# Next block's normalisation in a block's first units, sigmoids by tanh, last block's steps in smaller pieces: causal attention with a linear memory, and a gated feed-forward, on eight cores

## The chip, the cores and the metric

The kernel runs on one Trainium2 chip, on all 8 cores with no exchange between them. The metric is the device time of the slowest core in microseconds. Each execution is listed with the span of each core and the TensorE clock that it was granted.

## The reference

Input x is 2 x 2048 tokens of 256 channels; W_k2 is scaled by 64. In short:

```python
def attn(x):                       # 16 heads of 16 channels, scale 1/4; v is x itself
    q, k = split(x @ W_attn)
    y = causal_softmax(q @ k.T * scale) @ v
    e = v[1:] - y[:-1]             # next token's value less this token's output
    qa = -leaky_relu(-q[1:] * scale, 0.02)
    ka = sigmoid(0.02 * (x[:-1] @ W_k2) * scale)
    y2 = tril(qa @ ka.T) @ e       # linear, no softmax; shifted by one token
    return (y + y2) @ W_proj

def ffn(x):                        # 256 -> 768 -> 256, integer weights / 127
    return (silu(x @ wg.T) * (x @ wu.T)) @ wd.T

x = x + layernorm(attn(layernorm(x)))
x = x + layernorm(ffn(layernorm(x)))
```

## The kernel before

Each core owns 512 tokens and computes attention over a window of 2048 tokens that ends with them, padded in front where the sequence is shorter. `valid` is 0 on the padding. The window is worked through in stretches: three blocks of 512 queries (blocks 0 to 2) and the own block in two halves of 256 (stretches 3 and 4; both belong to block 3). Stretch times head group (four heads) gives the groups q = 0 to 19: groups 0 to 3 are block 0, 4 to 7 block 1, 8 to 11 block 2, 12 to 15 the first own half, 16 to 19 the second. A group is a chain of units. A unit is one chunk of 128 keys for 512 queries, or two chunks for 256 queries. Groups of block 0, 1, 2 have 4, 8, 12 units, groups 12 to 15 have 7, groups 16 to 19 have 8. "14.5" is unit 5 of group 14 (the first is 14.0).

In a unit TensorE makes the scores of two heads (L982), the weighted sum of the unit two before (`values`, L999, LAG = 2), the scores of the other two heads (L982), and then the steps that the schedule puts behind this unit. ScalarE takes the exponentials of the two halves (L575) and then its share of the steps. GpSimd sets the weights of later keys to zero on the diagonal (L507). The next scores of a half wait for the exponential that read the last ones. A weighted sum waits for both exponentials and, on the diagonal, for the masks.

The order of everything else is written out by hand in `schedule()` (L95 to L143): a list of steps, each with the unit that it stands behind. Within one unit the steps come in the order in which the list is written. Every engine goes through the same list and does its own share. An engine works in its order: what stands behind a wait waits too. The steps that matter here:

- L(n, 0 to 2): normalisation of block n on VectorE: moments; reciprocal root in twelve small instructions; the product (L657). It ends in xn_block, which SP stores to DRAM (L360).
- X: transposes of xn_block (TensorE L1069, ScalarE copy L593), and GpSimd's copy of the values. S, with s as its first half: projections q and k (L1040), split into fp16 parts and stored. B: a bound on the scores. K, V: parts of ka and qa.
- F, with f as its first half: x @ W_k2 (L1049) and the sigmoid. In block 0 ScalarE does Sigmoid. In blocks 1 to 3 it does Exp of the negative (L613), GpSimd adds one (L486), VectorE takes the reciprocal (L917, step R) and GpSimd multiplies by `valid` (L498, step R).
- T(q): transposes of the copied o_ps (L1083) and the division by the sum on VectorE; then GpSimd makes e = v_next - y (L516). v_next is loaded by SP (L407): rows shifted by one token, so that the last comes from the next block, and the load waits until that block's xn is stored. The copy of o_ps of group q - 1 (L771, `o_evac`) stands in VectorE's order ahead of the steps of unit 2 of group q.
- G, M: sums of ka times e for the state (L1092), added or made to chunk states on VectorE (L805 to L813). A(q, c): local products of the linear attention (L1106), masked on VectorE (L930, "am"). Y: states times qa, y, and am times e (L1115, L1117, L1120), copied to z_t (L938).
- For stretch 3, among groups 16 to 19: P (projection, L1029), E(0 to 5) (two normalisations on VectorE), N (transposes, L1130), U(0 to 5) (one sixth of the hidden layer each, L1138), D (down projection, L1147), Z(0 to 2) (last normalisation and the output). silu in U: ScalarE Exp (L625), on VectorE plus one, reciprocal, product, product (L878 to L884), then GpSimd splits h in two fp16 parts (L525, L527).
- For stretch 4 the same steps run behind the last unit, in the tail; there U's silu is ScalarE's Silu, with one VectorE operation behind it.

Steps that TensorE writes take the two PSUM banks of aux_ps in turn, in the order of the list (`bank_of`, `use_of`); small letters use the bank of their capital. A step's first matmul waits until the engines have read the use before the last in its bank. SP has its own order of transfers (L409 to L472).

The heart of it in three lines, TensorE in a unit, and VectorE's place for o_evac:

```python
scores(q, u, 0); values(q, u - LAG); scores(q, u, 1)
for name, args in steps_after(FIRST[q] + u): step(name, args)
if u == LAG and q: o_evac(q - 1)     # VectorE, ahead of its steps of that unit
```

## Time and profile before

| | us |
|---|---|
| three runs, median (lowest to highest) | 422.9 (422.31 to 425.09) |
| the profiled execution, its own time | 424.78 |
| span of its slowest core, core 4 | 423.1 |
| spans of the eight cores | 417.9 to 423.1 |
| TensorE / ScalarE / VectorE / GpSimd busy on core 4 | 381.5 / 304.5 / 176.2 / 110.0 |

The profile is of one execution, on the core that took longest. Places in it are microseconds from the first instruction. A share of busy time is a mean over parts with different limits, so the windows and the timeline are needed to see what ends a wait. TensorE's matmuls are pipelined, so rows overlap, and the distance between two starts says more than a duration.

### The profile page before, as it was taken

Reading aid. Unit: us, or ns where it says so; the run is one execution under the profiler, and the core shown is the slowest. Engines: PE = TensorE matmul, PEld = TensorE weight load, DVE = VectorE, ACT = ScalarE, POOL = GpSimd, SP = SyncE. Lnnn points to the kernel's source line nnn. Section 1 sums busy time; section 2 is a strip of 40 time slices with the busy share of each in tenths; the row PEclk is TensorE's granted clock in tenths of the full one; section 3 lists DMA queues with packets and bytes.
Section 4 is the critical chain, followed back from the end, with each engine's and each line's share of the span. In section 5 each row is a group of like instructions: output and inputs, shape, how many; then the busy total and the mean of one; then the engine's idle time right before and its main releaser. Section 6 shows DMA issues by size and latency. Waiting matters only on the chain.

```text
span 423.1 us, 9000 instructions; the slowest of 8 cores (417.9 to 423.1 us)
## 1 busy us (share of the span) xinstructions
PE 381.5 (90%) x3490; PEld 159.5 (38%) x3490; DVE 176.2 (42%) x469; ACT 304.5 (72%) x372; POOL 110.0 (26%) x203
## 2 busy tenths in 40 slices
PE   7968989987999998999988999999999997997982
PEld 2442334322232432223322244454463543545552
DVE  5680352670323075243623012231216577543645
ACT  1236778884869898988899999889868885592040
POOL 6024344534031344012340304120101122301010
PEclk9986999997999999999999999999999998999998
DMA  6768554011153101124103162320100000000000
GB/s 159 153 195 201 148 153 102 1 51 25 63 138 88 40 0 59 56 75 143 32 26 132 41 155 78 130 46 9 40 8 2 8 2 9 2 26 2 0 2 29
DMA packets 35413, 27.78 MB, mean 66 GB/s; under 512 B 10897, under 2 KB 34578, under 8 KB 35346
## 3 DMA queue, kind: packets, MB, share of 16 engines
q1 hardware_dynamic: 35362, 27.12, 23.6%
q8 instruction: 30, 0.49, 0.5%
q14 instruction: 21, 0.17, 0.2%
HBM read 16.63 MB, written 10.49 MB: 64 GB/s over the span
## 4 chain that ended last, share of the span: by engine, by line
PE 68%; ACT 12%; DVE 9%; issue 8%; POOL 2%; ACTq 0%; DVEq 0%; POOLq 0%
PE o_ps L999 23%; PE s_ps L982 15%; ACT probs L575 9%; PE aux_ps L1040 8%; PE aux_ps L1049 4%; PE s_ps L1205 2%; PE s_ps L1154 2%; PE aux_ps L1083 2%; PE aux_ps L1092 2%; PE aux_ps L1138 2%; PE aux_ps L1147 1%; DVE e_padded L880 1%; PE aux_ps L1115 1%; PE aux_ps L1120 1%; PE o_ps L1029 1%
## 5 line engine op out<-in xcount | busy, mean ns | idle before, releaser
L575 ACT ACTIVATE probs<-s_ps 128x1024 f32<-128x1024 f32 (+3 forms) x312 | 273.5, 930 | 53.9 <-PE s_ps L982 51.2
L999 PE MATMUL o_ps<-probs,v_and_one 128*32 128x256 f32 (+3 forms) x1728 | 153.4, 453 | 4.8 <-POOL probs L507 4.8
L982 PE MATMUL s_ps<-q_stack,k_stack 52*128 52x256 f16 (+3 forms) x864 | 114.1, 309 | 12.2 <-ACT probs L575 10.8
L982 PEld LDWEIGHTS s_ps<-q_stack,k_stack 52*128 52x128 f16 x864 | 33.6, 94 | 145.6 <-ACT probs L575 93.9
L507 POOL TENSOR_SCALAR_AFFINE_SELECT probs<-probs 128x256 f32<-128x256 f32 x128 | 50.6, 407 | 109.9 <-ACT probs L575 108.9
L999 PEld LDWEIGHTS o_ps<-probs,v_and_one 128*32 128x32 f32 x1728 | 40.8, 110 | 46.9 <-issue 27.5
L516 POOL TENSOR_TENSOR e_padded<-v_next,y_padded 128x256 f32<-128x256 f32 (+1 forms) x20 | 12.4, 619 | 108.1 <-DVE y_padded L786 97.7
L1040 PE MATMUL aux_ps<-xn_t,w_all 128*128 128x512 f32 x64 | 36.2, 661 | 0.3 <-ACT xn_t L593 0.2
L683 DVE SCALAR_TENSOR_TENSOR parts_sb<-aux_ps,part_scale,parts_sb 128x512 f16<-128x512 f32 x16 | 12.0, 749 | 48.7 <-ACT parts_sb L600 48.5
L771 DVE COPY o_t<-o_ps 128x512 f32<-128x512 f32 (+1 forms) x20 | 11.6, 581 | 28.0 <-PE o_ps L999 27.6
L917 DVE RECIPROCAL ka_exp<-ka_exp 128x256 f32<-128x256 f32 x12 | 20.4, 1728 | 0.9 <-POOL ka_exp L486 0.8
L498 POOL TENSOR_SCALAR ka_tokens<-ka_exp,valid 128x256 f32<-128x256 f32 x16 | 14.8, 930 | 19.9 <-ACT ka_exp L613 15.9
L778 DVE TENSOR_SCALAR inv_sum<-aux_ps 128x16 f32<-128x16 f32 (+1 forms) x20 | 3.4, 169 | 39.2 <-PE aux_ps L1083 39.0
L1049 PE MATMUL aux_ps<-w_all,xn_t 128*128 128x256 f32 x64 | 18.9, 429 | 0.0
L600 ACT ACTIVATE parts_sb<-aux_ps,part_scale 128x512 f16<-128x512 f32 x16 | 11.0, 687 | 8.0 <-PE aux_ps L1040 7.9
L930 DVE SCALAR_TENSOR_TENSOR local_products<-aux_ps,qa_unscale,before 128x512 f32<-128x512 f32 x16 | 12.0, 748 | 9.9 <-PE aux_ps L1106 9.6
L617 ACT CAST x1n_t_hi<-aux_ps 128x512 f16<-128x512 f32 x2 | 1.2, 582 | 20.4 <-PE aux_ps L1130 20.4
L1049 PEld LDWEIGHTS aux_ps<-w_all,xn_t 128*128 128x128 f32 x64 | 12.2, 207 | 4.2 <-issue 2.7
L1040 PEld LDWEIGHTS aux_ps<-xn_t,w_all 128*128 128x128 f32 x64 | 10.3, 196 | 8.3 <-issue 5.5
L593 ACT COPY xn_t<-aux_ps 128x512 f32<-128x512 f32 x8 | 4.7, 595 | 12.2 <-PE aux_ps L1069 12.2
L486 POOL TENSOR_SCALAR ka_exp<-ka_exp 128x512 f32<-128x512 f32 x6 | 8.9, 1491 | 15.7 <-ACT ka_exp L613 15.7
L1083 PE MATMUL aux_ps<-ident_f,o_t 128*128 128x128 f32 x64 | 11.3, 288 | 1.6 <-DVE o_t L771 1.6
(131 smaller groups left out, 339.6 us busy)
## 6 DMA issues: line engine op xcount, KB each, us to landing
parts_dram<-parts_sb SPq DMA_DIRECT2D x20, 256.0 KB, 2.3
k_stack<-parts_dram SPq DMA_DIRECT2D x16, 192.0 KB, 3.5
q_stack<-parts_dram SPq DMA_DIRECT2D x16, 192.0 KB, 4.0
parts_dram<-parts_sb SPq DMA_DIRECT2D x20, 128.0 KB, 2.5
x_block<-in_x SPq DMA_DIRECT2D x4, 512.0 KB, 6.0
xn_dram<-xn_block SPq DMA_DIRECT2D x4, 512.0 KB, 5.4
v_next<-xn_dram SPq DMA_DIRECT2D x12, 128.0 KB, 2.8
ka_stack<-parts_dram SPq DMA_DIRECT2D x4, 192.0 KB, 3.5
```

The costliest lines, as they stand in the source:

```text
L498: nc.gpsimd.tensor_scalar(kan[:, n % 2, i], kex[:, i], valid[:, tile:tile + 1], None, ALU.mult).then_inc(kan_ready, 1)
L507: nc.gpsimd.affine_select(tile, tile, [[0, 2], [1, P]], ALU.is_ge, fill=no_weight, base=0, channel_multiplier=-1).then_inc(masked, 1)
L516: nc.gpsimd.tensor_tensor(e[:, 0:k, :, 0:D], vnext[:, q % 2, 0:k].rearrange("p i (j d) -> p i j d", d=D), y[:, 0:k, :, 0:D], ALU.subtract) ...
L575: nc.scalar.activation(pr[:, unit % PRING, half, :, t0:t1], s_ps[:, 2 * half:2 * half + 2, t0:t1], ACT.Exp, scale=exp_scale).then_inc(prob ...
L683: last = nc.vector.scalar_tensor_tensor(hi_lo[:, s, 1], src, scale, hi_lo[:, s, 0], ALU.mult, ALU.subtract).then_inc(lo_ready, 1)
L917: nc.vector.reciprocal(kex[:, i], kex[:, i]).then_inc(inverse_ready, 1)
L930: nc.vector.scalar_tensor_tensor(am[:, c], bank.rearrange("p (j t) -> p j t", j=HG), usc[:], before[:].unsqueeze(1).to_broadcast([P, HG, P ...
L982: last = nc.tensor.matmul(s_ps[:, 2 * half + odd, at + t0:at + LEN[q]], ks[of, pair, chunk * P:(chunk + 1) * P], qs[of, pair, OFF[q] + t0: ...
L999: last = nc.tensor.matmul(o_ps[PAD * j:PAD * (j + 1), q % 2, t0:LEN[q]], va[:, chunk, v0:v0 + PAD], pr[:, unit % PRING, j // 2, j % 2, at ...
L1040: last = nc.tensor.matmul(bank, w[:, k, c0:c0 + P], xt[:, k], start=(k == 0), stop=(k == KT - 1), skip_group_check=True)
L1049: last = nc.tensor.matmul(bank[:, i * C:(i + 1) * C], xt[:, k, tok], w[:, k, 0:C], start=(k == 0), stop=(k == KT - 1), skip_group_check=True)
L1083: last = nc.tensor.transpose(bank[:, i * P:(i + 1) * P], ot[:, i * P:(i + 1) * P], idf[:])
```

## The change

The normalisation of blocks 2 and 3 moves into the first three units of block 1's and block 2's first group. Both sigmoids are written as (1 + tanh(x / 2)) / 2: ScalarE does Tanh for every F and U, in the first block and the tail as well; one VectorE operation makes ka ((tanh + 1) times `valid`, which now holds one half), and h is two VectorE operations everywhere. GpSimd's two functions for the sigmoid go. In groups 12 to 18 the A's move into units 0 and 1 of the next group, T, M, Y stand in units 2, 4 and 6, and Y's first four products are a step y of their own in unit 5. P and D are halved in the same way (p, d), E, U and Z stand elsewhere, and the sums of P and D are copied out of their bank before the normalisation (not in the tail). The functions `one_and_exp` and `valid_features` (L482 to L498) are removed with their semaphores.

```diff
-    add(q + 1, [(i, "L", (2, i)) for i in range(3)] + [(4, "X", (2, 0)), (5, "X", (2, 1)), (7, "s", (2, 0))])
+    add(q, [(i, "L", (2, i)) for i in range(3)])
+    add(q + 1, [(4, "X", (2, 0)), (5, "X", (2, 1)), (7, "s", (2, 0))])
...
-    add(q, [(8, "L", (3, 0)), (9, "L", (3, 1)), (10, "L", (3, 2)), (11, "X", (3, 0))])
+    add(q, [(i, "L", (3, i)) for i in range(3)] + [(11, "X", (3, 0))])
...
         elif q < OWN_Q:
             add(q + 1, [(3, "T", (q,)), (6, "G", (q,))])
         else:
-            add(q, [(UNITS[q] - 2 + c, "A", (q, c)) for c in range(CPH)])
-            add(q + 1, [(2, "T", (q,)), (4, "M", (q,)), (5, "Y", (q,))] if q < OWN_Q + NG else [(3, "T", (q,)), (5, "M", (q,)), (6, "Y", (q,))])
+            if q < GROUPS - 1:
+                add(q + 1, [(0, "A", (q, 0)), (1, "A", (q, 1))])
+            else:
+                add(q, [(UNITS[q] - 1, "A", (q, 0)), (UNITS[q] - 1, "A", (q, 1))])
+            add(q + 1, [(2, "T", (q,)), (4, "M", (q,)), (5, "y", (q,)), (6, "Y", (q,))])
     n = NS - 2
     q = OWN_Q + NG
-    add(q, [(6, "P", (n,)), (6, "E", (n, 0))])
-    add(q + 1, [(0, "E", (n, 1)), (1, "E", (n, 2)), (2, "E", (n, 3)), (4, "E", (n, 4)), (5, "E", (n, 5)), (7, "N", (n,))])
-    add(q + 2, [(m + (m > 2), "U", (n, m)) for m in range(NH)])
-    add(q + 3, [(0, "D", (n,)), (0, "Z", (n, 0)), (1, "Z", (n, 1)), (4, "Z", (n, 2))])
+    add(q, [(6, "p", (n,)), (7, "P", (n,)), (7, "E", (n, 0))])
+    add(q + 1, [(u, "E", (n, u + 1)) for u in range(5)] + [(7, "N", (n,))])
+    add(q + 2, [(u, "U", (n, m)) for m, u in enumerate((0, 1, 3, 6, 7))])
+    add(q + 3, [(0, "U", (n, 5)), (1, "d", (n,)), (3, "D", (n,)), (3, "Z", (n, 0)), (4, "Z", (n, 1)), (6, "Z", (n, 2))])
     n = NS - 1
-    add(GROUPS, [(9, "E", (n, i)) for i in range(6)] + [(9, "N", (n,))] + [(9, "U", (n, m)) for m in range(NH)] + [(9, "D", (n,))] + [(9, "Z", (n, i)) for i in range(3)])
+    add(GROUPS, [(9, "E", (n, i)) for i in range(6)] + [(9, "N", (n,))] + [(9, "U", (n, m)) for m in range(NH)] + [(9, "d", (n,)), (9, "D", (n,))] + [(9, "Z", (n, i)) for i in range(3)])
...
-BANKLESS = ("L", "R", "V", "E", "Z", "s", "f")
+BANKLESS = ("L", "R", "V", "E", "Z", "s", "f", "p", "y", "d")
...
-                            func, scale = (ACT.Exp, -MA_SCALE) if n else (ACT.Sigmoid, MA_SCALE)
-                            nc.scalar.activation(kex[:, 2 * c:2 * c + 2], bank.rearrange("p (i c) -> p i c", c=C), func, scale=scale).then_inc(done, 1)
+                            nc.scalar.activation(kex[:, 2 * c:2 * c + 2], bank.rearrange("p (i c) -> p i c", c=C), ACT.Tanh, scale=MA_SCALE / 2).then_inc(done, 1)
...
-                            func, scale = (ACT.Silu, WSCALE) if n == NS - 1 else (ACT.Exp, -WSCALE)
-                            nc.scalar.activation(sg[m % 2], bank[:, 0:HALF], func, scale=scale).then_inc(silu_ready, 1)
+                            nc.scalar.activation(sg[m % 2], bank[:, 0:HALF], ACT.Tanh, scale=WSCALE / 2).then_inc(silu_ready, 1)
...
-                    sums = tail_ps if tail else aux[:, bank_of("P", n)]
+                    sums = token_rows(tail_ps) if tail else [x1[:, i, :] for i in range(CPH)]
                     if part == 0:
                         if tail:
                             dve.wait_ge(a_up, 1)
                         else:
-                            step_up(dve, "P", n)
+                            bank, done, use = taken("P", n)
+                            nc.vector.tensor_copy(x1[:].rearrange("p i c -> p (i c)"), bank).then_inc(done, 1)
+                            dve.wait_ge(done, use)
                         dve.wait_ge(own_in, 16)
-                        moments(token_rows(sums), 0, z)
+                        moments(sums, 0, z)
                     elif part == 1:
...
-                        normed(a, token_rows(sums), 0, z, a_normed)
-                        if not tail:
-                            dve.sem_inc(read[bank_of("P", n)], 1)
...
-                    if n < NS - 1:
-                        nc.vector.tensor_scalar(sg[m % 2], sg[m % 2], 1.0, None, ALU.add).then_inc(silu_chain, 1)
-                        dve.wait_ge(silu_chain, 3 * i + 1)
-                        nc.vector.reciprocal(sg[m % 2], sg[m % 2]).then_inc(silu_chain, 1)
-                        dve.wait_ge(silu_chain, 3 * i + 2)
-                        nc.vector.scalar_tensor_tensor(sg[m % 2], bank[:, 0:HALF], WSCALE, sg[m % 2], ALU.mult, ALU.mult).then_inc(silu_chain, 1)
-                        dve.wait_ge(silu_chain, 3 * i + 3)
-                    nc.vector.scalar_tensor_tensor(h[:, m], bank[:, HALF:], WSCALE / 2, sg[m % 2], ALU.mult, ALU.mult).then_inc(done, 1)
+                    nc.vector.scalar_tensor_tensor(sg[m % 2], sg[m % 2], 1.0, bank[:, 0:HALF], ALU.add, ALU.mult).then_inc(silu_chain, 1)
+                    dve.wait_ge(silu_chain, i + 1)
+                    nc.vector.scalar_tensor_tensor(h[:, m], bank[:, HALF:], WSCALE * WSCALE / 4, sg[m % 2], ALU.mult, ALU.mult).then_inc(done, 1)
...
-                    bank = aux[:, bank_of("D", n)]
+                    tail = n == NS - 1
+                    src = token_rows(aux[:, bank_of("D", n)]) if tail else [a[:, i, :] for i in range(CPH)]
                     if part == 0:
-                        step_up(dve, "D", n)
-                        moments(token_rows(bank), 2, z)
+                        bank, done, use = taken("D", n)
+                        if not tail:
+                            nc.vector.tensor_copy(a[:].rearrange("p i c -> p (i c)"), bank).then_inc(done, 1)
+                            dve.wait_ge(done, use)
+                        moments(src, 2, z)
...
-                    elif name == "R" and args[0]:
+                    elif name == "R":
                         n, i = args
-                        dve.wait_ge(one_ready, 2 * (n - 1) + i // 2 + 1)
-                        nc.vector.reciprocal(kex[:, i], kex[:, i]).then_inc(inverse_ready, 1)
+                        step_read(dve, "F", n, i // 2)
+                        if n == 0:
+                            dve.wait_ge(consts_in, 96)
+                        if n >= 2 and i == 0:
+                            step_up(dve, "G", NG * (n - 1) - 1)
+                        tile = n * TPB + i
+                        nc.vector.tensor_scalar(kan[:, n % 2, i], kex[:, i], 1.0, valid[:, tile:tile + 1], ALU.add, ALU.mult).then_inc(kan_ready, 1)
...
+                def states(bank, q):
+                    pe.wait_ge(gm_ready, q - OWN_Q + 1)
+                    pe.wait_ge(gm_chain, q - OWN_Q + 1)
+                    for c in range(CPH):
+                        tok = slice(c * P, (c + 1) * P)
+                        nc.tensor.matmul(bank[:, tok], gm[:, c].rearrange("p j d -> p (j d)"), qat[:, q % NG // 2, OFF[q] + c * P:OFF[q] + (c + 1) * P],
+                                         start=(c == 0), stop=False, skip_group_check=True)
+                        nc.tensor.matmul(bank[:, tok], y[:, c].rearrange("p j d -> p (j d)"), idf[:], start=False, stop=False, skip_group_check=True)
+                def down(bank, n, ks):
+                    for k in ks:
+                        pe.wait_ge((hl_even, hl_odd)[k % 2], NH // 2 * (n - OWN) + k // 2 + 1)
+                        for i in range(CPH):
+                            for part in (hh, hl):
+                                last = nc.tensor.matmul(bank[:, i * C:(i + 1) * C], part[:, k, i * P:(i + 1) * P], wd[:, k], start=(k == 0 and i == 0 and part is hh),
+                                                        stop=(k == NH - 1 and part is hl), skip_group_check=True)
+                    return last
...
+                    if name == "p":
+                        pe.wait_ge(wp_in, 16 * HG)
+                        project(bank, args[0], range(2))
+                        return
+                    if name == "y":
+                        states(bank, *args)
+                        return
+                    if name == "d":
+                        down(bank, *args, range(NH // 2))
                         return
...
-                        last = project(bank, args[0], range(NG))
+                        last = project(bank, args[0], range(2, NG))
...
-        valid = np.ones(T, np.float32)
+        valid = np.full(T, 0.5, np.float32)
```

## Rows read from the trace of the kernel before

**Rows 1.** The page, head and part 1

```profile
span 423.1 us, 9000 instructions; the slowest of 8 cores (417.9 to 423.1 us)
PE 381.5 (90%) x3490; PEld 159.5 (38%) x3490; DVE 176.2 (42%) x469; ACT 304.5 (72%) x372; POOL 110.0 (26%) x203
```

**Rows 2.** Cores: span and granted clock of core 1

```profile
core 1: 419.6 us, clock 0.989
```

**Rows 3.** Timeline at the start, ScalarE: start, us, engine, line, operation

```profile
30.68 1.28 ACT L575 ACT_TABLE_LOAD   x1
```

**Rows 4.** Groups by line, 83 to 88 us: busy, mean ns, idle before

```profile
L999 PE MATMUL o_ps<-probs,v_and_one 128*32 128x384 f32 (+3 forms) x31 | 3.0, 436 | 1.3 <-POOL probs L507 1.3
```

**Rows 5.** Groups by line and shape, whole span: busy us, mean ns

```profile
L575 ACT ACTIVATE probs<-s_ps 128x1024 f32<-128x1024 f32 x240 | 232.8, 1029 | 32.4 <-PE s_ps L982 30.7
L771 DVE COPY o_t<-o_ps 128x512 f32<-128x512 f32 x12 | 8.2, 686 | 17.2 <-PE o_ps L999 17.0
L825 DVE TENSOR_SCALAR attended<-aux_ps,mv 128x256 f32<-128x256 f32 x6 | 3.0, 538 | 0.1
L825 DVE TENSOR_SCALAR x1n<-x,mv 128x256 f32<-128x256 f32 x4 | 1.5, 408 | 0.1
```

**Rows 6.** Timeline of group 5, three engines; idle before in brackets

```profile
95.35 0.91 SPq L407 DMA_DIRECT2D v_next<-xn_dram  x2
98.54 0.72 POOL L516 TENSOR_TENSOR e_padded<-v_next,y_padded 128x256 f32<-128x256 f32 x1 [10.38 <-ACT xn_t L593]
100.13 1.94 PE L999 MATMUL o_ps<-probs,v_and_one 128*32 128x512 f32 x8 [2.66 <-POOL probs L507]
```

**Rows 7.** Windows (PE, PEld, DVE, ACT, POOL, clock); 5.6-5.7, twins, core 1

```profile
97.88:107.31 9.43, 7.18 (x38) 2.39 (x42) 0.21 (x1) 1.98 (x5) 4.72 (x10) 0.64 0.05 11
137.86:139.53 1.67, 1.67 (x24) 0.84 (x20) 0.17 (x1) 1.19 (x3) 0.92 (x3) 1.00 0.00 0
123.72:126.04 2.32, 2.32 (x18) 0.64 (x20) 0.39 (x2) 0.76 (x2) 1.11 (x3) 1.00 0.22 77
99.16:104.83 5.67, 4.41 (x38) 1.67 (x42) 0.21 (x1) 1.99 (x5) 4.39 (x10) 1.00 0.05 11
```

**Rows 8.** Timeline of 8.11, TensorE

```profile
164.88 0.63 PE L1069 MATMUL aux_ps<-ident_f,xn_block 128*128 128x128 f32 x4 [0.76 <-DVE xn_block L657]
```

**Rows 9.** Windows of groups 14, 17, 18, and 18 on core 1

```profile
270.20:285.22 15.02, 14.41 (x216) 7.02 (x208) 3.83 (x12) 13.35 (x16) 3.39 (x6) 1.00 0.17 33
320.56:337.75 17.19, 16.41 (x236) 7.72 (x228) 10.93 (x44) 15.63 (x18) 2.30 (x6) 1.00 0.02 5
337.75:365.03 27.28, 23.65 (x288) 12.04 (x282) 20.39 (x32) 18.22 (x24) 6.31 (x13) 0.94 0.02 4
335.31:361.37 26.06, 22.19 (x288) 11.76 (x282) 20.42 (x32) 18.20 (x24) 6.32 (x13) 1.00 0.02 5
```

**Rows 10.** Timeline of group 17's beginning, VectorE

```profile
317.98 0.76 DVE L176 BATCH_NORM_STATS2 st<-aux_ps 128x6 f32<-128x256 f32 x2 [2.90 <-PE aux_ps L1029]
319.85 0.75 DVE L930 SCALAR_TENSOR_TENSOR local_products<-aux_ps,qa_unscale,before 128x512 f32<-128x512 f32 x1 [0.83 <-PE aux_ps L1106]
322.92 0.16 DVE L193 SCALAR_TENSOR_TENSOR mv<-nt 128x2 f32<-128x2 f32 x1
324.87 0.41 DVE L771 COPY o_t<-o_ps 128x256 f32<-128x256 f32 x1
```

**Rows 11.** Timeline of group 18, TensorE

```profile
354.94 0.28 PE L1138 MATMUL aux_ps<-x1n_t_hi,w_gate_sb 128*128 128x256 f16 x1 [1.67 <-DVE w_int L884]
```

**Rows 12.** Timeline of the tail, TensorE and VectorE

```profile
406.31 0.27 PE L1138 MATMUL aux_ps<-x1n_t_hi,w_gate_sb 128*128 128x256 f16 x1 [1.59 <-DVE x1n_t_lo L863]
406.42 0.27 PE L1138 MATMUL aux_ps<-x1n_t_lo,w_gate_sb 128*128 128x256 f16 x1
407.86 0.42 DVE L884 SCALAR_TENSOR_TENSOR w_int<-aux_ps,y_padded 128x256 f32<-128x256 f32 x1 [1.69 <-ACT y_padded L625]
412.44 0.28 PE L1147 MATMUL aux_ps<-w_down_sb,ka_tokens 128*128 128x256 f16 x1
```

More of the change, by code:

```diff
@@ L900, in fed @@
                     else:
-                        normed(a, token_rows(bank), 2, z, f_normed)
-                        dve.sem_inc(read[bank_of("D", n)], 1)
+                        normed(a, src, 2, z, f_normed)
                         nc.vector.tensor_tensor(x1n[:], a[:], x1[:], ALU.add).then_inc(out_ready, 1)
@@ L1140, in step @@
                     else:
-                        n, = args
-                        for k in range(NH):
-                            pe.wait_ge((hl_even, hl_odd)[k % 2], NH // 2 * (n - OWN) + k // 2 + 1)
-                            for i in range(CPH):
-                                for part in (hh, hl):
-                                    last = nc.tensor.matmul(bank[:, i * C:(i + 1) * C], part[:, k, i * P:(i + 1) * P], wd[:, k], start=(k == 0 and i == 0 and part is hh),
-                                                            stop=(k == NH - 1 and part is hl), skip_group_check=True)
+                        last = down(bank, *args, range(NH // 2, NH))
                     last.then_inc(up[b], 1)
```

32 lines of the change are left out of this document (4 added, 28 removed).

## Prediction

> **What bounds the kernel now.** I read the page first: TensorE is busy for 90% of a 423.1 us span, ScalarE for 72%, VectorE for 42%, GpSimd for 26% [rows 1]. That leaves TensorE some 42 us of idling and no engine near a second bound, so each edit is priced by one question: does TensorE stop here, or run at half clock, and for whom? The list of cores came next: core 4 is the slowest, core 1 with 419.6 us an undisturbed one [rows 2]. I carry both, since the time is the slowest core's. Then I cut the trace at the first exponential of each unit and looked for units longer than their twins; windows cut at those places give the lengths. Last came the timeline around each long one.
>
> **Start.** ScalarE loads a table at 30.68 for 1.28 us, between block 0's sigmoid and the first exponential, whose scores are already there [rows 3]. With tanh the load goes, if tanh and exp need no reload between them. What is late next are the transposes of block 1, behind its normalisation. I take 1.1 off; the ends are 1.28 and 0.5 (the transposes eat the rest).
>
> **Sigmoid of block 1 off GpSimd.** Between 83 and 88 TensorE waits three times for a mask that queued behind a `valid` product on GpSimd, 1.3 in all [rows 4]. R becomes one VectorE instruction of about 0.41 (the x1n form of L825, 128x256 from SBUF, has 408 ns [rows 5]), four a block, in a queue that here loses the reciprocals. So 1.3 of waits go. ScalarE's own pace catches part of it: 0.9 off, ends 0.4 and 1.3. In blocks 2 and 3 no such wait is in the trace: zero, covered by twelve units of exponentials.
>
> **Next block's normalisation earlier.** At 100.13 TensorE has idled 2.66 us for masks; GpSimd was stuck in e_padded until 98.54, for v_next, whose load is issued only at 95.35 [rows 6], because it reads a row of the next block and so waits for that block's normalised rows in DRAM. The normalisation moves from 5.0–5.2 to 4.0–4.2. Its first two parts then run while VectorE is idle, the third right behind the copy of o_ps, so the store can go near 75 instead of 92 and v_next is there 15 us before it is wanted. What are units 5.6 and 5.7 worth without the stall? Their twins 7.6 (with G) and 6.7 (with an s) take 1.67 and 2.32, together 3.99; on core 4 the two take 9.43, with the clock at 0.64 of full speed, on core 1 at full clock 5.67 [rows 7]. Off: 5.4 on core 4, 1.7 on core 1. For block 3 the same move ends one wait: the transposes at 164.88 stood 0.76 for xn_block, and ScalarE a little longer behind them [rows 8]. 1.0 off, ends 0.7 and 1.1. The queue of SP keeps its order; the stores only come out sooner.
>
> **A, y and Y in groups 12 to 16.** Group 14 takes 15.02 with TensorE busy 14.41 [rows 9]. The 0.61 idle lies in its first two units, which carry no step, while 14.5 carries Y and an A. The change puts the A's into these two and splits Y's matmuls over two units. TensorE's work is the same, so at most 0.6 a group is to be had; I take 0.4 in each of five: 2.0 off, ends 0 and 3.0.
>
> **Group 17: a new wait.** Before, P ends at 317.9, where VectorE's moments begin (0.76 from 317.98, and 0.25); then come am (0.75 at 319.85), the reciprocal root (twelve small instructions, the last at 322.92), normed and x1; the copy of o_ps that T(16) needs starts at 324.87 and takes 0.41: it is done 7.4 after P [rows 10]. T(16) sat in 17.3 and didn't notice. Now three things move together. P ends a unit later, in 16.7. T(16) moves up to 17.2. And between P and the copy stand two am's, not one, and a copy of the bank (0.69, the 512-column L771 [rows 5]), less 0.26 as the two L825 read SBUF at 0.41 and not PSUM at 0.54 [rows 5]. From P's end: first reads 0.1, copy and moments 1.75, am until 2.7, root until 5.3, am until 6.1, normed and x1 until 7.7, o_ps until 8.1. TensorE reaches T(16) two units and the scores and values of a third after P: 2 x 1.9 + 1.65 = 5.45 (a unit of ScalarE's two full exponentials is 2 x 232.8 / 240 = 1.94 [rows 5]). So TensorE, which works in order, stands 2.7 us with the next scores queued behind T, and ScalarE runs dry behind it. About 0.6 of group 17's 0.78 idle (17.19 less 16.41 [rows 9]) goes by the spreading above. Net 2.1 on; the ends are 0.6 off (no wait) and 3.5 on.
>
> The Trainium skill (VectorE: DVE Perf Modes, Rules for kernel authors) says to copy a matmul's output to SBUF first where many operations follow on it. By that rule E(3,0) would come out cheaper; by the rows above it costs 0.69 to save 0.26, so group 17 would be 0.4 shorter without the copy, and the wait 2.3.
>
> **Group 18.** On core 1 it takes 26.06 with TensorE busy 22.19 [rows 9]; the idle time is U waiting for h, as 1.67 at 354.94 [rows 11]. An h of four VectorE operations, one a reciprocal, becomes two of 0.42 [rows 12]. U, the sixth, moves to group 19, about 0.97 (eight matmuls at the 0.11 between the first two at 406.31 and 406.42, and 0.1 around them [rows 12]). TensorE's work becomes 21.2. Left idle: 0.3 for T(17) behind U(3,1)'s h. So 21.5: 4.6 off. Core 4 took 27.28 at 0.94 of full clock [rows 9] and gives the 1.2 back too: 5.8. Ends: 3.5 and 5.
>
> **Group 19.** U(3,5) comes, 0.97. The half step d is put behind A(18,1) in the same unit and, counting banks by the order of the steps, into the same bank, so it waits for am: VectorE is in U(3,5)'s h until then, am takes 0.75, in all 0.9. D itself is as long as before. The moved A's cancel but for 0.1. 2.0 on, ends 1.0 and 2.9.
>
> **Tail.** U to U over one bank is a loop of latency: from U(4,0) at 406.31 to D at 412.44 three rounds, 2.04 each [rows 12]. An h of two operations adds 0.42 and a semaphore to each: 3 x 0.45, of which the last overlaps D's ordered start a little. 1.3 on, ends 0.8 and 1.5. Silu's table load stood beside the wait for the first U and gives nothing.
>
> **Sum.** Core 1: -1.1 -0.9 -1.7 -1.0 -2.0 +2.1 -4.6 +2.0 +1.3 = -5.9, 413.7. Core 4: the same with -5.4 and -5.8, -10.8, 412.3. The slowest core is then one that was quiet before. The 2.66 us idle was followed by half clock on core 4 and not on core 1 [rows 7], so the new 2.7 will be so on some: 0.6 more, 414.3 for the slowest. Around the span lay 1.7 (424.8 less 423.1), which makes 416.0 against 424.8 of the profiled execution. That execution was 1.9 above the median of 422.9; core 4's clock is part of it, and that part is gone, so I give half back: **415.0**.
>
> **Rivals.**
> A. The new waits are not there (VectorE overlaps, or d's bank is free) and the tail hides its second operation. For it: my order of VectorE's queue comes from reading, not from a row. Against: every duration in it is one. 415.0 - 2.7 - 0.9 - 0.6 = 410.8. Chance 0.15.
> B. The stall at 100 stays or a clock loss takes its place: v_next is held by something later than the store, or the 2.7 in group 17 halves the clock on the slowest core for as long as on core 4 at 100 (9.43 against 5.67, 3.8 [rows 7]). 415.0 + 3.8 = 418.8. For it: a wait of that length did it before. Against: of two cores with the same wait, one kept its clock [rows 7]. Chance 0.13, about a third of it still faster.
> C. Slower than before: tanh and exp do not share a table, and each tanh puts two loads of 1.28 [rows 3] into ScalarE's stream. The place is each F and each U among the exponentials, 12 of them; ScalarE has about 0.4 free there, so 2.1 each: 25 on, some 440. It decides from the fifth such place on. For it: the trace shows no tanh, and it shows a load between sigmoid and exp. Against: it shows none between exp and the copies. Chance 0.05.
> The Trainium skill (ScalarE: Activation LUTs, Table sets: the hidden batching unit) lists tanh in exp's set, so that going from one to the other needs no load; by that rule C falls and the start's 1.1 is sure.
>
> The forecast itself has 0.67. A measurement of this kernel tells about 1% from no change: faster than 418.7 has 0.67 + 0.15 + 0.04 = 0.86, within 1% 0.08, slower 0.06. The range takes in A (410.8, a little less for larger savings in groups 12 to 16) and B (418.8): 410.0 to 419.5.
>
> **What would show it.** One table load in all and no gap before the first exponential; units 5.6 and 5.7 near 4.0 on every core; no mask behind ka_tokens; groups 14 and 15 near 14.6; TensorE waiting for o_t at T(16) for 2 to 3 us; U never waiting over 0.5 for h in group 18; a wait for am ahead of L1147 in 19.1; the tail's three rounds near 2.5. I am wrong if there are loads beside tanh, if T(16) doesn't wait, or if the savings before group 12 are under 3 us on core 1.

## The result, and the profile after

The changed kernel takes 418.1 us (median of 4 runs, 417.54 to 419.06) against 422.7 before (median of 4); the ratio is 0.9861, 95% interval 0.9822 to 0.990. It is faster by 1.4%. The forecast of 415.0 was 3.1 too low; the time lies in its range and beside the 418.8 of rival B. The profiled execution took 417.71. Ratios here and below leave out executions in which the cores of one die ran at a lower granted clock and the time was some per cent longer. The first parts of the page of the slowest core, to be read beside [rows 1]:

```profile
span 415.9 us, 8975 instructions; the slowest of 8 cores (411.4 to 416.0 us)
PE 377.3 (91%) x3490; PEld 158.6 (38%) x3490; DVE 150.4 (36%) x469; ACT 301.8 (73%) x369; POOL 87.2 (21%) x181
```

VectorE is busy 26 us less and GpSimd 23 us less, TensorE 4 us less: most of what was taken off was never on the path. Two rows of the view of the cores, core 1 beside [rows 2]:

```profile
core 1: 413.8 us, clock 0.981
core 4: 411.4 us, clock 0.991
```

Core 4, the slowest before, is now the fastest. Next the windows of core 1, cut at the first exponential of a unit as in [rows 7] and [rows 9] (length, then busy time and count of PE, PEld, DVE, ACT, POOL, then the granted clock, the share of the DMA engines and GB/s): units 4.2 and 4.3, units 5.6 and 5.7, groups 14, 17 and 18, and units 19.0 to 19.6.

```profile
69.17:77.69 8.52, 6.51 (x36) 2.11 (x39) 4.65 (x22) 4.09 (x4) 0.00 (x0) 0.80 0.18 63
97.01:100.94 3.93, 3.93 (x38) 1.49 (x34) 0.21 (x1) 1.98 (x5) 2.67 (x6) 1.00 0.00 0
261.94:276.56 14.62, 14.34 (x212) 7.10 (x212) 3.82 (x12) 13.46 (x15) 3.39 (x6) 1.00 0.16 35
311.26:331.75 20.49, 18.20 (x244) 8.63 (x247) 11.51 (x48) 16.04 (x17) 1.52 (x4) 0.92 0.02 5
331.75:352.55 20.80, 20.24 (x268) 10.71 (x261) 7.76 (x19) 17.70 (x22) 5.56 (x13) 1.00 0.02 5
352.55:371.37 18.82, 17.97 (x240) 9.77 (x243) 8.64 (x31) 14.31 (x16) 3.70 (x9) 1.00 0.01 2
```

Units 5.6 and 5.7 are the 3.93 that was forecast, and so they are on every core; group 14 fell from 15.02 to 14.62, group 18 from 26.06 to 20.80 with TensorE idle for 0.56. Three windows are longer than before: the last one with 18.82 against 16.98, where 2.0 more was forecast; group 17 with 20.49 against 17.2; and the first one. Units 4.2 and 4.3, and then 19.0 to 19.6, in the trace of before, core 1:

```profile
74.11:79.05 4.94, 4.94 (x36) 1.81 (x38) 0.79 (x3) 3.99 (x5) 1.34 (x1) 1.00 0.00 0
361.37:378.35 16.98, 16.43 (x224) 8.44 (x216) 8.26 (x31) 13.44 (x15) 2.96 (x7) 1.00 0.05 16
```

Units 4.2 and 4.3 took 4.94 on every core, at full clock and without idling; now they take 8.52 at 0.80 of full clock on core 1, and 6.6 to 9.5 over the eight. That stretch was not in the prediction as a cost.

**The miss, in the timeline.** VectorE around the beginning of group 4, TensorE's next product of F(1,1), and L(3,0) in group 8 (start, duration, then the instruction; idle before it in brackets), core 1 of the changed kernel:

```profile
65.57 1.41 DVE L180 BATCH_NORM_STATS2 st<-x_block 128x6 f32<-128x256 f32 x4 [0.75 <-issue]
67.01 0.31 DVE L184 BATCH_NORM_AGGREGATE mv<-st 128x2 f32<-128x6 f32 x3
69.71 0.18 DVE L184 BATCH_NORM_AGGREGATE mv<-st 128x2 f32<-128x6 f32 x1 [2.39 <-issue]
72.20 0.21 DVE L773 COPY state<-aux_ps 64x64 f32<-64x64 f32 x1
72.46 1.13 PE L1053 MATMUL aux_ps<-w_all,xn_t 128*128 128x256 f32 x4 [2.01 <-DVE state L773]
136.50 1.41 DVE L180 BATCH_NORM_STATS2 st<-x_block 128x6 f32<-128x256 f32 x4 [3.29 <-issue]
```

At 67.3 VectorE has done four moments and three of four aggregates of L(2,0). The fourth, which waits for nothing new, starts at 69.71, after a pause of 2.39 that the trace puts down to "issue". Then come the twelve instructions of the root, L(2,1), and only at 72.20 the copy of G(2)'s sums. TensorE has needed their bank since 70.45 for f(1,1) and stands 2.01 (1.6 to 3.0 over the cores); then it works at half clock (1.2 of 2.4 GHz) for 3.4 us on six of the eight cores. In group 8 a pause of 3.29 stands ahead of L(3,0), where nobody waits for VectorE.

**Group 17** (VectorE, and TensorE's T(16)), beside [rows 10]:

```profile
310.93 0.69 DVE L823 COPY x<-aux_ps 128x512 f32<-128x512 f32 x1 [5.04 <-PE aux_ps L1014]
315.73 0.75 DVE L915 SCALAR_TENSOR_TENSOR local_products<-aux_ps,qa_unscale,before 128x512 f32<-128x512 f32 x1
316.40 0.73 DVE L806 TENSOR_SCALAR attended<-x,mv 128x256 f32<-128x256 f32 x2
317.16 0.69 DVE L831 TENSOR_TENSOR x<-x_own,attended 128x512 f32<-128x512 f32 x1
317.77 0.42 DVE L752 COPY o_t<-o_ps 128x256 f32<-128x256 f32 x1
318.33 0.41 PE L1097 MATMUL aux_ps<-ident_f,o_t 128*128 128x128 f32 x2 [2.03 <-DVE o_t L752]
```

The bank is copied at 310.93, the second am stands in front of normed and x1, and the copy of o_ps ends at 318.18, 7.3 behind P's end at 310.8. TensorE was there at 316.30, 5.5 behind P as worked out, and has waited 2.03. It is the predicted queue, in the predicted order; its work had been summed to 8.1, so the wait to 2.7. Seven cores then ran 3.4 us at half clock: group 17 takes 20.5 on them and 19.3 on core 4, which kept its clock.

**Groups 18, 19 and the tail**, TensorE on core 1, beside [rows 11] and [rows 12]:

```profile
338.67 0.41 PE L1097 MATMUL aux_ps<-ident_f,o_t 128*128 128x128 f32 x2 [0.54 <-DVE o_t L752]
357.55 0.28 PE L1043 MATMUL aux_ps<-w_down_sb,ka_tokens 128*128 128x256 f16 x1 [0.85 <-DVE local_products L915]
395.66 0.27 PE L1144 MATMUL aux_ps<-x1n_t_hi,w_gate_sb 128*128 128x256 f16 x1 [1.59 <-DVE x1n_t_lo L845]
398.14 0.28 PE L1144 MATMUL aux_ps<-x1n_t_hi,w_gate_sb 128*128 128x256 f16 x1 [0.57 <-DVE w_int L860]
403.15 0.28 PE L1043 MATMUL aux_ps<-w_down_sb,ka_tokens 128*128 128x256 f16 x1
```

T(17) waits 0.54 behind U(3,1)'s h (0.3 was forecast), d waits 0.85 for am (0.9), and the tail's rounds are 2.50 each, at 395.66, 398.14, 400.64 and 403.15. From U(4,0) to D it is 7.49 against 6.13, so 1.36 more (1.3).

**Start and masks**, ScalarE at the first exponential and TensorE's weighted sums from 81.2 to 86.5, core 1, beside [rows 3] and [rows 4]:

```profile
30.60 0.60 ACT L595 ACTIVATE ka_exp<-aux_ps 128x512 f32<-128x512 f32 x1 [2.19 <-PE aux_ps L1053]
31.13 1.94 ACT L557 ACTIVATE probs<-s_ps 128x1024 f32<-128x1024 f32 x2
```

```profile
L984 PE MATMUL o_ps<-probs,v_and_one 128*32 128x512 f32 (+3 forms) x32 | 3.5, 485 | 0.0
```

On core 1 the first exponential follows the last tanh at once. On core 2 it still waits, for its scores, so not every core gets back the whole load: the median of the eight first exponentials moves from 32.5 to 31.6 us, by 0.9. The 1.3 of waits for masks is 0.0.

### The profile page after: what moved, and what is told of

The parts are those of the page before. It is cut to its first block, busy times and chain, and to the rows that moved or that the text cites. A ratio compares the mean times of both kernels' runs of the same rounds, so it can differ in the third digit from the quotient of the medians.

```text
span 415.9 us, 8975 instructions; the slowest of 8 cores (411.4 to 416.0 us)
## 1 busy us (share of the span) xinstructions
PE 377.3 (91%) x3490; PEld 158.6 (38%) x3490; DVE 150.4 (36%) x469; ACT 301.8 (73%) x369; POOL 87.2 (21%) x181
## 4 chain that ended last, share of the span: by engine, by line
PE 74%; ACT 8%; issue 7%; DVE 7%; DMA 2%; POOL 0%; DVEq 0%; ACTq 0%; SPq 0%; POOLq 0%
PE o_ps L984 27%; PE s_ps L967 18%; PE aux_ps L1025 8%; ACT probs L557 7%; PE aux_ps L1053 4%; PE s_ps L1204 2%; PE aux_ps L1097 2%; PE aux_ps L1144 2%; PE aux_ps L1106 2%; DMA x_block<-in_x 2%; PE aux_ps L1043 1%; PE aux_ps L1033 1%; PE aux_ps L1127 1%; PE aux_ps L1014 1%; PE o_ps L1014 1%
## 5 line engine op out<-in xcount | busy, mean ns | idle before, releaser
L984 PE MATMUL o_ps<-probs,v_and_one 128*32 128x256 f32 (+3 forms) x1728 | 151.5, 448 | 0.6 <-POOL probs L493 0.6
L1025 PE MATMUL aux_ps<-xn_t,w_all 128*128 128x512 f32 x64 | 34.6, 636 | 0.0
L1053 PE MATMUL aux_ps<-w_all,xn_t 128*128 128x256 f32 x64 | 19.2, 436 | 3.0 <-DVE state L773 3.0
L923 DVE COPY z_t<-aux_ps 128x256 f32<-128x256 f32 x8 | 3.4, 425 | 28.2 <-PE aux_ps L1127 24.5
L1153 PE MATMUL s_ps<-probs 128*128 128x512 bf16 x34 | 9.4, 445 | 3.1 <-DVE probs L933 3.1
L1106 PE MATMUL aux_ps<-e_padded,ka_tokens 128*64 128x64 f32 x128 | 11.7, 230 | 0.0
```

The lines of the kernel that those rows point to most:

```text
L984: last = nc.tensor.matmul(o_ps[PAD * j:PAD * (j + 1), q % 2, t0:LEN[q]], va[:, chunk, v0:v0 + PAD], pr[:, unit % PRING, j // 2, j % 2, at ...
L1025: last = nc.tensor.matmul(bank, w[:, k, c0:c0 + P], xt[:, k], start=(k == 0), stop=(k == KT - 1), skip_group_check=True)
L1053: last = nc.tensor.matmul(bank[:, i * C:(i + 1) * C], xt[:, k, tok], w[:, k, 0:C], start=(k == 0), stop=(k == KT - 1), skip_group_check=True)
L1106: last = nc.tensor.matmul(bank[half_of(q), r * CG:(r + 1) * CG], kan[:, n % 2, c0 + c, q % NG * CG:(q % NG + 1) * CG], e[:, c, :, 0:D], st ...
```

## The experiments

The medians below come from several chips, whose kernel before took 423 to 425, so a kernel is compared by its ratio to before. The intervals are about 0.5% wide to either side and overlap for most single edits. The verdicts on single edits therefore rest on the traces, where most units without half clock have the same length to 0.02 on all eight cores (those that wait for VectorE's pause or for v_next do not); the times only stand beside them.

**1. The normalisation of block 2 back in group 5.**

```diff
-    add(q, [(i, "L", (2, i)) for i in range(3)])
-    add(q + 1, [(4, "X", (2, 0)), ...
+    add(q + 1, [(i, "L", (2, i)) for i in range(3)] + [(4, "X", (2, 0)), ...
```

> The changed kernel with one part undone: the normalisation of block 2 back in units 5.0 to 5.2. Theory: in the changed kernel TensorE waits 2.0 us in 4.2 for G(2)'s copy, which stands on VectorE behind L(2,0) and L(2,1) and behind a pause of 2.4 us after a branch; so here 4.2 is 2.70 again and 4.3 2.24 on every core, group 4 17.6 and not 20.8. The wait for v_next's masks in 5.6 is back, so group 5 is 18.1 and up, not 15.9. Together about nothing: 417 to 420. Rival (something else stalls 4.2, such as the load of x): 4.2 stays at 4.4 to 6.3 and the wait in 5.6 comes on top: 420 to 423.

Measured: 415.9, ratio 0.9806 (0.9758 to 0.9853). Windows of 4.2 and 4.3 and of 5.6 and 5.7, core 1:

```profile
69.97:74.91 4.94, 4.94 (x36) 1.81 (x39) 0.79 (x3) 3.99 (x4) 0.00 (x0) 1.00 0.01 2
94.22:99.02 4.80, 4.41 (x38) 1.67 (x42) 0.21 (x1) 1.98 (x5) 3.52 (x8) 1.00 0.00 0
```

Units 4.2 and 4.3 are 4.94 on every core, as the theory says. The wait in group 5 came back far smaller than expected: 5.6 and 5.7 take 4.80, not 5.67 (4.5 to 5.2 over the cores), and group 5 takes 16.8 against 15.9. So with tanh already in, the move of L(2) was worth 0.9 on core 1 and cost 3.6. The rest of the saving at v_next had another source. Before, L(2) stood behind VectorE's four reciprocals of block 1 (two of them take 3.36 from 83.81 on core 1), which tanh removes, and v_next's load was issued 2.7 us ahead of unit 5.6; here, with L at its old place too, it is issued 3.7 ahead. GpSimd has lost its two functions as well, and no run parts the two. The time expected, 417 to 420, was too high for that reason.

**2. The same steps one unit later, behind G(2).** They start in 4.1; the new line stands below the loop that adds the G's, so they come behind G(2) in the order.

```diff
-    add(q, [(i, "L", (2, i)) for i in range(3)])
...
+    add(NG, [(1 + i, "L", (2, i)) for i in range(3)]) 
```

> The changed kernel with L(2, 0 to 2) one unit later and behind G(2) in VectorE's order: 4.1, 4.2, 4.3. Theory (the queue ahead of G(2)'s copy is the price): 4.2 is 2.70, TensorE idles under 0.2 in it, no half clock at 74; group 4 is 17.6 to 17.9; v_next is still early and 5.6 stays 1.6. 418.1 - 3.2 = 414.9, range 414 to 416. Rival (the pause of VectorE costs wherever its queue stands, or the order isn't the cause): group 4 stays above 19.5, time 417 to 418.5.

Measured: 415.0, ratio 0.9798 (0.9746 to 0.985). Units 4.2 and 4.3, core 1:

```profile
70.60:75.54 4.94, 4.94 (x36) 1.81 (x38) 4.34 (x23) 3.99 (x5) 0.00 (x0) 1.00 0.01 3
```

The normalisation is done in this window (VectorE busy 4.34) and TensorE never idles in it. Group 4 takes 17.2 and group 5 15.9 on every core: both gains, and the cost is gone. The order of one queue was the cause of the wait.

**3 and 4. What the pause is.** VectorE has a branch at the head of groups 0, 4, 8 and 12: it loads a flag and jumps over the code for large scores (`maxima`), which these inputs never need. The kernel of experiment 3 leaves out flag load, branch and code on VectorE; that of experiment 4 keeps the branch and leaves out only the code, so that the jump is short.

```diff
-                        slow = dve.value_load(flag[0:1, n:n + 1], min_val=0, max_val=1)
-                        with dve.If(slow > 0):
-                            maxima(n)
```

> The changed kernel without VectorE's branch at the head of groups 0, 4, 8 and 12 (flag load and the code for large scores that it jumps over; left out: that code on VectorE). Theory (the pause is code that is loaded behind the taken branch): the 2.0 to 3.2 us before the fourth BATCH_NORM_AGGREGATE of L(2,0) are gone and so are the 2.9 us between the branch and L(3,0); G(2)'s copy comes 2.4 earlier, 4.2 waits under 0.3: 414.5 to 416. Rival (the pause belongs to this place in the instruction stream, a block of code that ends there, or to the load of x at the same time): a pause of 2 us or more stays within some ten instructions of L(2,0), and the time is 417.5 to 418.5.

```diff
                         with dve.If(slow > 0):
-                            maxima(n)
+                            dve.wait_ge(flag_ready, n + 1)
```

> The changed kernel with VectorE's branch kept and its body (the code for large scores, left out) cut to a single wait, so that the jump is short. Theory 1 (a long jump: the target isn't loaded yet, and the code comes by DMA): no pause behind either branch, L(2,0) runs through, 4.2 is 2.70, group 4 17.2, 414.5 to 416. Theory 2 (any branch that is taken empties what was loaded ahead): the pauses of 2 to 3 us stay behind both branches, 4.2 4.3 or more, 417.5 to 418.5.

Measured without the branch: 414.7, ratio 0.9779 (0.9732 to 0.9826). VectorE in groups 4 and 8, core 1:

```profile
67.61 0.38 DVE L184 BATCH_NORM_AGGREGATE mv<-st 128x2 f32<-128x6 f32 x4
70.29 0.22 DVE L773 COPY state<-aux_ps 64x64 f32<-64x64 f32 x1
131.00 1.39 DVE L180 BATCH_NORM_STATS2 st<-x_block 128x6 f32<-128x256 f32 x4
```

The four aggregates run together, G(2)'s copy comes at 70.29, and in group 8 L(3,0) starts with no idle before it. Group 4 takes 17.2 on all cores. Measured with the short branch: 414.4, ratio 0.9788 (0.9764 to 0.9812). VectorE at the same places, core 1:

```profile
67.03 1.41 DVE L180 BATCH_NORM_STATS2 st<-x_block 128x6 f32<-128x256 f32 x4 [0.43 <-issue]
68.46 0.38 DVE L184 BATCH_NORM_AGGREGATE mv<-st 128x2 f32<-128x6 f32 x4
132.03 1.41 DVE L180 BATCH_NORM_STATS2 st<-x_block 128x6 f32<-128x256 f32 x4 [0.63 <-issue]
```

A branch that is taken costs 0.43 and 0.63 with its flag load, and no pause follows. So it is the length of the jump. The queue that brings instructions shows the same. Its entry on the page of the changed kernel (packets, MB, share), and then on that of the short branch:

```profile
q14 instruction: 21, 0.17, 0.1%
```

```profile
q14 instruction: 14, 0.11, 0.1%
```

With the long bodies half as much again is fetched, 21 packets against 14, and in the changed kernel one packet lies in each of the two pauses, at 67.93 and 134.59 on core 1; with the short branch none lies at either place. The Trainium skill (Runtime: NRT & Kernel Launch, Instruction fetch mechanics) says that a branch to a target outside of the code already loaded waits for a DMA fetch before execution goes on; the two kernels agree, with 2.39 and 3.29 us for the long jump and none for the short one, but for one thing: in group 4 seven instructions ran before the pause came.

**5 and 6. E(3) behind T(16).** First the root moves behind T(16), then E(3,3) also moves behind M(16).

```diff
-    add(q + 1, [(u, "E", (n, u + 1)) for u in range(5)] + [(7, "N", (n,))])
+    add(q + 1, [(u, "E", (n, i)) for u, i in ((2, 1), (3, 2), (3, 3), (4, 4), (5, 5))] + [(7, "N", (n,))])
```

> The changed kernel with E(3,1) from 17.0 to 17.2 (behind T(16)) and E(3,2) to 17.3. Theory (T(16) waits because the root, normed and x1 stand ahead of the copy of o_ps): the 2.03 us wait in 17.2 falls under 0.2, the half clock at 320 goes with it; group 17 17.2 or a little less, not 20.5; N(3) in 17.7 still finds x1n ready. 418.1 - 3.2 = 414.9, range 414 to 416. Rival (am or the copy of o_ps itself is what is late): at least 1.3 of the wait stays, 416.5 to 418.

Measured: 417.9, ratio 0.9851 (0.9798 to 0.9904). T(16) no longer waits and no core loses its clock in group 17, but the group is 18.4 and not 17.2. VectorE and TensorE in 17.5, core 0:

```profile
322.66 0.19 DVE L786 TENSOR_TENSOR chunk_states_padded<-state,own_head 128x64 f32<-128x64 f32 x1
323.45 0.46 PE L1033 MATMUL aux_ps<-qa_t,chunk_states_padded 128*128 128x128 f32 x2 [1.17 <-DVE chunk_states_padded L794]
```

The wait moved: y(16) stands 1.17 for the chunk states. M's product was made at 320.20, but VectorE took up its sums at 322.66, behind normed, x1 and the moments. So the order of the queue was what held T(16), as the theory has it, but the order that was put in its place made another step late, and the time fell into the rival's range. The 2.1 that the trace gained in group 17 don't show in the median, within its interval.

```diff
+    ... ((2, 1), (3, 2), (4, 3), (5, 4), (5, 5)) ...
```

> As the run before it on group 17 (E(3,1) in 17.2, E(3,2) in 17.3), and E(3,3) one unit later still, in 17.4 behind M(16), E(3,4) in 17.5. There T(16) no longer waited, but y(16) stood 1.17 in 17.5 for the chunk states, whose VectorE work was ready at 320.6 and began at 322.7 behind normed, x1 and the moments. Theory (it is only the order of one queue): that wait goes too, 17.5 is 2.4 to 2.6, group 17 17.2 to 17.4 on every core: 3.2 below the changed kernel, some 414.9. Rival (VectorE is simply full between P and M, so the wait moves on): another unit of group 17 or N(3) in 17.7 is over 0.8 longer, group 17 stays at 18.2 or more.

Measured: 416.1, ratio 0.980 (0.9762 to 0.9839). Group 17, core 1:

```profile
310.27:327.64 17.37, 16.92 (x244) 8.23 (x247) 11.97 (x48) 15.84 (x17) 1.51 (x4) 1.00 0.02 6
```

17.4 on every core, with 0.45 of idling: 3.1 below seven of the changed kernel's cores, of which 1.9 is the wait (19.28 on core 4, which kept its clock) and 1.2 the clock. Nothing is late behind it; N(3) is as before.

**7. d one unit later.**

```diff
-    add(q + 3, [(0, "U", (n, 5)), (1, "d", (n,)), ...
+    add(q + 3, [(0, "U", (n, 5)), (2, "d", (n,)), ...
```

> The changed kernel with the half step d one unit later, in 19.2 behind T(18). Theory (TensorE waits 0.85 in 19.1 because d's bank is the one that A(18,1) wrote and am has to read first): 19.1 falls from 3.99 to about 1.9 and 19.2 rises from 2.25 to 3.5; the two together fall by 0.7 to 0.9. Rival (d waits for h's sixths from GpSimd, or ScalarE is what is late): the two together fall by less than 0.3.

One execution, 417.2. Units 19.1 to 19.3, core 1:

```profile
357.60:365.56 7.96, 7.96 (x106) 4.68 (x109) 2.92 (x8) 5.93 (x8) 1.52 (x3) 1.00 0.01 2
```

19.1 and 19.2 fell from 6.24 to 4.89, by 1.35 where 0.7 to 0.9 was expected, and D's unit 19.3 rose by 0.23; the three took 9.08 and take 7.96, with no idling, 1.1 less. The bank was the cause.

**8. Silu in the tail.**

```diff
-                            nc.scalar.activation(sg[m % 2], bank[:, 0:HALF], ACT.Tanh, scale=WSCALE / 2)
+                            nc.scalar.activation(sg[m % 2], bank[:, 0:HALF], ACT.Silu if n == NS - 1 else ACT.Tanh, scale=WSCALE if n == NS - 1 else WSCALE / 2)
...
+                    if n < NS - 1:
+                        nc.vector.scalar_tensor_tensor(sg[m % 2], sg[m % 2], 1.0, bank[:, 0:HALF], ALU.add, ALU.mult).then_inc(silu_chain, 1)
+                        dve.wait_ge(silu_chain, i + 1)
...
```

> The changed kernel with the tail's silu as before: ScalarE's Silu and one VectorE operation. Theory (each round of the tail carries one VectorE operation more): from the first product of U(4,0) to the first of D 6.1 and not 7.5, 1.3 to 1.4 less in the last stretch; Silu's table load of 1.28 lies beside the wait for the transposes. Rival (the loads or the order of d set the tail): under 0.5 less.

One execution, 416.4. From U(4,0) to D it is 6.12 again (394.48 to 400.60 on core 1), and everything from 19.7 on takes 40.97 against 42.46. The table load stands at 393.52 on core 1 and ends at 394.80, before U(4,0)'s sums are there; it costs nothing.

**9. Sigmoid in block 0.**

```diff
-                            nc.scalar.activation(kex[:, ...], ..., ACT.Tanh, scale=MA_SCALE / 2)
+                            nc.scalar.activation(kex[:, ...], ..., ACT.Tanh if n else ACT.Sigmoid, scale=MA_SCALE / 2 if n else MA_SCALE)
```

> The changed kernel with ScalarE's Sigmoid in block 0 alone (ka of block 0 then comes out of other numbers). Theory: a second table load of 1.28 stands again between the last sigmoid and the first exponential, which come right behind each other in the changed kernel; the first exponential is 1.1 to 1.3 later behind the last step of F(0), and unit 0.0 is no shorter. Rival (the transposes of block 1 set this time anyway): 0.0 or 0.1 is shorter by 0.5 or more.

One execution, 421.8. (VectorE still adds one and halves here, so block 0's ka is wrong in this kernel; it shows durations only.) ScalarE at the first exponential, core 1:

```profile
31.56 0.60 ACT L595 ACTIVATE ka_exp<-aux_ps 128x512 f32<-128x512 f32 x1 [1.13 <-PE aux_ps L1053]
32.18 1.28 ACT L557 ACT_TABLE_LOAD   x1
33.47 1.94 ACT L557 ACTIVATE probs<-s_ps 128x1024 f32<-128x1024 f32 x2
```

The load is back, 1.28 on the path, and 0.0 keeps its 2.29: the transposes do not catch up, so on core 1 the whole 1.28 counts. There is more. Group 0 takes 8.5 at full clock. It took 10.0 or more on seven cores before and on five here, its third and fourth units being longer at half clock. In the profiled executions of the changed kernel and the eleven others without this load it did so in 13 of 96 cases (some half clock falls into group 0 in 23 of them). With 12 of 16 on the other side, the load seems to have cost 1.5 on most cores beyond its own length. How the two hang together no run shows, and one execution of each kernel with the load is little to go by.

**10. The old silu in stretch 3.** ScalarE does Exp of the negative for it again, and VectorE the four operations, at the new places.

```diff
...
+                    if n < NS - 1:
+                        nc.vector.tensor_scalar(sg[m % 2], sg[m % 2], 1.0, None, ALU.add).then_inc(silu_chain, 1)
+                        dve.wait_ge(silu_chain, 3 * i + 1)
+                        nc.vector.reciprocal(sg[m % 2], sg[m % 2]).then_inc(silu_chain, 1)
+                        dve.wait_ge(silu_chain, 3 * i + 2)
+                        nc.vector.scalar_tensor_tensor(sg[m % 2], bank[:, 0:HALF], WSCALE, sg[m % 2], ALU.mult, ALU.mult).then_inc(silu_chain, 1)
...
```

> The changed kernel with the old silu for stretch 3: Exp, then four VectorE operations with a reciprocal. Theory (the long h is what TensorE waited for, wherever U follows U by a unit): U in neighbouring units (18.0 and 18.1, 18.6 and 18.7, 18.7 and 19.0) waits 0.8 to 1.7 again, groups 18 and 19.0 together 2 to 4 longer (23.7 now). Rival (the gain of group 18 came from the places of U, M and Y): under 1 longer.

One execution, 432.2. VectorE's reciprocal, and TensorE's waits in groups 18 and 19, core 1:

```profile
335.10 1.75 DVE L861 RECIPROCAL y_padded<-y_padded 128x256 f32<-128x256 f32 x1
337.83 0.28 PE L1152 MATMUL aux_ps<-x1n_t_hi,w_gate_sb 128*128 128x256 f16 x1 [1.91 <-DVE w_int L868]
343.19 0.43 PE L1105 MATMUL aux_ps<-ident_f,o_t 128*128 128x128 f32 x2 [2.66 <-DVE o_t L752]
352.67 0.46 PE L1041 MATMUL aux_ps<-qa_t,chunk_states_padded 128*128 128x128 f32 x2 [1.42 <-DVE chunk_states_padded L794]
363.96 0.40 PE L1152 MATMUL aux_ps<-x1n_t_hi,w_gate_sb 128*128 128x256 f16 x1 [2.45 <-DVE w_int L868]
```

One reciprocal of 1.75 makes h so long that TensorE waits 1.91 for it at U(3,1), and T(17), y(17) and U(3,5) wait in its queue; d waits too. Group 18 takes 27.8, 19.0 and 19.1 together 13.4 (6.8 now). It is far more than was expected: the new places need the short h. At the old places the long h cost 3.9 of idling in group 18 [rows 9]; the short h at the old places was not tried.

**11. The A's back.** A(12) to A(14) stand in the last two units of their groups again, with y kept.

```diff
+            if q < OWN_Q + NG - 1:
+                add(q, [(UNITS[q] - 2 + c, "A", (q, c)) for c in range(CPH)])
```

> The changed kernel with A(12), A(13) and A(14) back in the last two units of their own groups; Y stays halved. Theory (the idle 0.6 of the first two units is filled by A, so it is A's place that brings the 0.4 a group): groups 13 and 14 15.0 and not 14.6, 0.2 idle more in each of their first two units. Rival (the halved Y is what helps): 14.6 stays.

One execution, 420.7. Group 14, core 1:

```profile
263.65:279.73 16.08, 14.48 (x212) 6.96 (x214) 3.83 (x12) 13.57 (x15) 3.39 (x6) 1.00 0.15 31
```

TensorE in its last unit, core 1:

```profile
279.07 0.28 PE L1122 MATMUL aux_ps<-qa_stack,ka_stack 48*128 48x128 f16 x2 [0.94 <-DVE local_products L917]
```

The group takes 16.08, longer than the 15.02 of [rows 9], and so does group 13; 15.0 had been expected. The idle time of the first two units is back (0.64 against 0.26), and 0.94 comes on top. The am of A(14,0) writes where Y(13) reads, so it starts when Y(13) is done, and Y(13) is now the step right ahead of A(14,1), which needs the bank that this am reads. So with Y halved and late, A has to move too. The other half, A moved with Y whole, was not tried.

**12. All of it.** The edits of 2, 6, 7 and 8 in one kernel.

> Four edits together: L(2) behind G(2), the parts of E(3) behind T(16) and M(16), d in 19.2, the tail's silu as before. Theory (the four are independent): group 4 17.2, group 17 17.3, units 19.1 and 19.2 0.8 less, tail 1.4 less: 418.1 - 3.6 - 3.2 - 0.8 - 1.4 = 409.1, range 408 to 410.5, faster than both kernels. Rival (a saved wait comes back later, as a half clock or as another wait): 411 to 414.

Measured: 409.5, ratio 0.9627 (0.9596 to 0.9657). The head of its page:

```profile
span 407.8 us, 8970 instructions; the slowest of 8 cores (405.2 to 407.8 us)
```

Group 4 is 17.2 and group 17 17.4 on every core, and no core loses its clock between 45 and 400 us. On core 1 the four stretches are shorter by 3.6, 3.1, 1.1 and 1.1, together 8.9 against the 9.0 that were summed. This kernel is 3.7% faster than the one before and some 2.4% faster than the changed one.

## Why the prediction was right or wrong

| step | forecast | in the traces |
|---|---|---|
| start | -1.1 | -1.28 of load, first exponential -0.9 (median of cores); half clock in group 0 on one core of eight, before on seven |
| masks, 4.6 to 5.0 | -0.9 | -0.8 (5.22 to 4.39) |
| 5.6 and 5.7 | -1.7, core 4 -5.4 | -1.7, core 4 -5.5 |
| same move, 4.2 and 4.3 | 0 | +3.6, core 4 +1.7 |
| X(3,0) | -1.0 | -0.8 (2.42 to 1.63) |
| groups 12 to 16 | -2.0 | -2.1 |
| group 17 | +2.1, with clock +2.7 | +3.3, core 4 +2.1 |
| group 18 | -4.6 | -5.3 |
| group 19, to 19.6 | +2.0 | +1.8 |
| tail | +1.3 | +1.4 (U(4,0) to D) |
| core 1, whole span | -5.9 | -5.8 (419.6 to 413.8) |

The last row agrees by luck. The steps in the table come to only -2 on core 1, because of the 3.6. The rest came from what nobody had priced: on core 1 the first exponential stands 3.3 us sooner (34.47 to 31.13), of which the load is 1.28, and group 0 is 1.6 shorter at full clock. The place of the first exponential lies anywhere from 30.4 to 33.6 us over the cores and kernels without the load. For the same reason the prediction's own sign of being wrong, less than 3 us saved before group 12 on core 1, didn't show: 4.8 were saved there, but without these two it is 1.1.

**The step that failed** is the one of the next block's normalisation. It priced the move by what it ends, put its cost at nothing, and said that its first two parts run while VectorE is idle. VectorE was idle there, but not free. A long jump at the head of group 4 makes it wait for code, which had cost nothing as long as its next work came late, and G(2)'s copy stands in its order behind L(2,0) and L(2,1). The prediction's first question was for whom TensorE stops; for L it looked at SP's queue and at the copy of o_ps and not at G(2), one unit on. Experiments 1 to 4 show both halves: without the pause the wait is gone, and with the long jump left in but G(2) in front it is gone too. The step was put at 0 and measured 3.6 on core 1 (1.7 on core 4).

**The credit for v_next** was placed wrongly within a right sum. Units 5.6 and 5.7 came out as forecast, but experiment 1 gives the move 0.9 on core 1 and the change to tanh the rest.

**Group 17** is the mechanism that was forecast, with the wait at 2.03 and not 2.7. The clock was under-priced: 0.6 was taken, and seven of eight cores lost 1.2. The prediction rests it on two cores "with the same wait" of which one kept its clock, and that is a misreading. In the trace of before, core 1's wait at v_next is 1.67 and not the 2.66 of core 4:

```profile
100.42 1.06 PE L999 MATMUL o_ps<-probs,v_and_one 128*32 128x512 f32 x8 [1.67 <-POOL probs L507]
```

Over the eight cores of that trace, the four that waited 2.0 to 3.1 (cores 0, 3, 4, 5) ran at half clock behind it, and the four that waited 1.67 to 2.01 did not. Rival B had named a clock loss there, at 3.8; its number was near, but most of what brought the time there was not in it. Rival A fell, since both waits were there. Rival C fell: the changed kernel has one table load in all, at 0.81, and tanh and exp follow each other without one. That agrees with the Trainium skill (ScalarE: Activation LUTs, Table sets: the hidden batching unit), which has both in one set.

**The copy of P's bank** was called an extra cost that the wait could do without. That was a wrong reading. A(16,1) uses P's bank, and on VectorE its am stands ahead of E(3,2), which would be the last to read P's sums there: without the copy the two would wait for each other. This follows from the order and the banks and wasn't tried. The copy earns its 0.69 by freeing the bank, not by the 0.26 of cheaper reads. The Trainium skill (VectorE: DVE Perf Modes, Rules for kernel authors) offers the copy for the reads' sake; on the reads alone the rows here leave it 0.4 in debt.

**Groups 12 to 16, 18, 19 and the tail** came out within 0.7 of the forecast each, by the mechanisms named. Experiment 11 adds that Y could not have been halved and moved without A, and experiment 10 that at the new places group 18 needs the short h.

## What to carry to other kernels

A moved step is paid by whoever stands behind it: write down, for each engine that it uses, the next instruction another engine waits for, and when. Idle time of an engine is not free time if it hides a fetch of code, a flag or a branch; look there for the word "issue" as what ended the idle time. Where TensorE waited 2.0 us here, the price was that plus 1.2 to 1.7 of half clock on most cores. And before a sum that fits is taken as a proof, each term is to be read in the new trace: here a term of 3.6 was missing and the start's luck hid it.
